# Where the transposes of the expert stage stand among the matmuls: in two runs, or one by one between products of gate and up

**Trace summary.** One profiled execution on the slowest core, in us unless ns is written; L12 is line 12 of the kernel. 1 busy time (PEld: TensorE's weight loads), 2 busy tenths in 40 slices (PEclk: granted clock), 3 DMA queues, 4 the chain that ended last, 5 costly groups with the idle time before them and its releaser, 6 DMA issues.

```text
span 5824.6 us, 137298 instructions
## 1 busy us (share of the span) xinstructions
PE 5600.2 (96%) x34948; PEld 5200.9 (89%) x34949; DVE 2554.7 (44%) x5543; ACT 1839.7 (32%) x3614; POOL 3173.7 (54%) x2320
## 2 busy tenths in 40 slices
PE   8999999999996799999999999999999999999998
PEld 7888888888885799999999999999999999999998
DVE  6888888888887222222222222222222222222222
ACT  3222222222221333333333333333333333333333
POOL 4566556565655455455555555555555555555554
PEclk9999999999998899999999999999999999999999
DMA  2001010101000454555455555545555555454554
GB/s 79 31 27 33 22 33 22 33 22 33 27 29 23 126 108 106 120 106 121 106 122 109 118 110 116 112 106 119 109 114 114 111 117 108 104 122 105 122 110 101
DMA packets 258543, 503.60 MB, mean 86 GB/s; under 512 B 118434, under 2 KB 118691, under 8 KB 249700
## 3 DMA queue, kind: packets, MB, share of 16 engines
q0 software_dynamic: 138640, 287.15, 26.5%
q1 hardware_dynamic: 119764, 214.95, 11.1%
HBM read 320.47 MB, written 181.48 MB: 86 GB/s over the span
## 4 chain that ended last, share of the span: by engine, by line
PE 67%; issue 0%; DMA 0%; ACT 0%; DVE 0%; ACTq 0%; SPq 0%; POOL 0%; POOLq 0%
PE bank L1501 20%; PE bank L1503 20%; PE bank L1502 20%; PE bank L1495 4%; PE bank L1522 3%; DMA slot_b<-slots 0%; DMA xg<-h_rows,slot_b 0%; ACTq L1434 0%; POOL out L1392 0%; DVE xlo L1309 0%; ACT xhi L1448 0%; ACT y L1464 0%; SPq L1264 0%; ACTq L1433 0%; DVE hlo L1319 0%
## 5 line engine op out<-in xcount | busy, mean ns | idle before, releaser
L1501 PE MATMUL bank<-whi,xhi 128*128 x4352 | 1515.1, 348 | 10.4 <-issue 6.0
L1502 PE MATMUL bank<-wlo,xhi 128*128 x4352 | 1467.2, 337 | 0.0
L1503 PE MATMUL bank<-whi,xlo 128*128 x4352 | 1467.1, 337 | 0.0
L1392 POOL DMA_INDIRECT out<-y,slot_b x544 | 866.0, 1592 | 926.3 <-DMA out<-y,slot_b 632.0
L1385 POOL DMA_INDIRECT xg<-h_rows,slot_b x549 | 546.1, 995 | 859.5 <-DMA slot_b<-slots 446.2
L1314 DVE TENSOR_TENSOR hm<-sg,bank 128x384 f32<-128x384 f32 x544 | 301.4, 554 | 1619.5 <-ACT sg L1453 1619.5
L1319 DVE TENSOR_TENSOR hlo<-bank,hhi 128x384 fp32r<-128x384 f32 x544 | 303.3, 558 | 1295.8 <-ACT hhi L1458 1295.8
L1501 PEld LDWEIGHTS bank<-whi,xhi 128*128 128x128 f32 x4352 | 817.3, 188 | 31.6 <-issue 23.0
L1502 PEld LDWEIGHTS bank<-wlo,xhi 128*128 128x128 f32 x4352 | 818.2, 188 | 0.0
L1503 PEld LDWEIGHTS bank<-whi,xlo 128*128 128x128 f32 x4352 | 816.7, 188 | 0.0
L1299 POOL TENSOR_TENSOR wlo<-raw,whi 128x3072 f32 (+1 forms) x128 | 697.1, 5446 | 55.2 <-ACT whi L1427 39.1
(11 more groups left out here) (203 smaller groups left out, 8239.9 us busy)
## 6 DMA issues: line engine op xcount, KB each, us to landing
raw<-in_w_experts SPq DMA_DIRECT2D x66, 2304.0 KB, 9.7
x<-in_x SPq DMA_DIRECT2D x66, 256.0 KB, 2.7
out<-x SPq DMA_DIRECT2D x64, 256.0 KB, 3.1
h_rows<-h SPq DMA_DIRECT2D x64, 256.0 KB, 3.3
slot_b<-slots SPq DMA_DIRECT2D x549, 1.0 KB, 1.7
xg<-h_rows,slot_b POOLq DMA_INDIRECT x549, 3.8
out<-y,slot_b POOLq DMA_INDIRECT x544, 4.8
slots<-pay,posi POOLq DMA_INDIRECT x512, 2.1
```

The lines of the kernel that those rows point to most:

```text
L1392: pool.indirect_dma_start(out_d, bass.IndirectOffsetOnAxis(ap=slot_b[:, j, 0:1], axis=0), y[:, j % 4, :], None, compute_op=ALU.add).then_i ...
L1501: nc.tensor.matmul(out, hi, w_hi[:, bass.ds(at, width)], start=start, stop=False)
L1502: nc.tensor.matmul(out, hi, w_lo[:, bass.ds(at, width)], start=False, stop=False)
L1503: return nc.tensor.matmul(out, lo, w_hi[:, bass.ds(at, width)], start=False, stop=stop)
```

**Starting point.**

| what | before |
|---|---|
| time, median of 3 runs | 5828.95 us (5827.17 to 5830.74) |
| span of the profiled execution | 5824.6 us |
| TensorE matmul (PE) busy | 5600.2 us, 96% |
| VectorE / ScalarE / GpSimd busy | 44% / 32% / 54% |
| chain of waits, share of PE | 67% (no other engine reaches 1%) |
| row transposes (L1495), one | 272 ns from start to end |
| granted TensorE clock, 4000 to 4200 us | 1.00 |
| PE busy in the same 200 us | 199.81 us |
| granted clock, 1000 to 1200 us (first stage) | 0.97 |

**Reference program.**

```python
x = L0_attn_out
x = x + attention(layernorm(x))
x = x + experts(layernorm(x))

def experts(hidden):                 # 8192 tokens, D = 512, F = 384, E = 64, TOP_K = 8
    x = hidden.reshape(-1, D)
    scores = softmax(x @ gate_w.T)
    topk_w, topk_ids = top_k(scores, TOP_K)
    topk_w = topk_w / (topk_w.sum(-1, keepdims=True) + 1e-20)
    sorted_tokens = x[sort_idx // TOP_K]               # rows grouped by expert
    g = ragged_dot(sorted_tokens, w_gate.T, group_sizes)
    u = ragged_dot(sorted_tokens, w_up.T, group_sizes)
    h = silu(g) * u
    out = ragged_dot(h, w_down.T, group_sizes)
    return (unsorted(out) * topk_w[..., None]).sum(axis=1)
```

**Modification.** The transposes are taken out of their two runs and put one by one into gate and up of tile t, each between the second and the third matmul of a product: the three of the SiLU products of tile t - 1 in the first three products, the four of the rows of tile t + 1 in the next four, none in the eighth. Down of tile t - 1 follows gate and up directly. ScalarE and VectorE take their work in the new order: the high and low parts of the SiLU products of tile t - 1, then those of the rows of tile t + 1, then SiLU of tile t. On ScalarE the high part of the SiLU products so comes behind the high parts of the next expert's weights (high_next), which it preceded. Two waits of TensorE that the new order implies are gone. A line that imports functools stands at the head of the file, so that all lines are two further down.

```diff
--- before.py
+++ after.py
@@ -1325,11 +1327,13 @@
             low_weights(dve, 0, DOWN, down_hi, down_split)
 
             def step(t, j):
+                if not is_first(t):
+                    low_h(t - 1, j - 1)
+                low_x(t + 1, j + 1)
                 hidden(t, j)
-                low_x(t + 1, j + 1)
-                low_h(t, j)
 
             run(dve, step, last)
+            low_h(last_tile(dve, last), GROUP - 1)
 
         @block.sync
         def _(sp):
@@ -1468,17 +1472,19 @@
             high_weights(0, *DOWN, down_hi)
 
             def step(t, j):
+                if not is_first(t):
+                    high_h(t - 1, j - 1)
+                high_x(t + 1, j + 1)
                 silu(t, j)
-                high_x(t + 1, j + 1)
                 before, now = beginning(t - 1), beginning(t)
                 if not is_first(t):
                     weigh(t - 1, j - 1)
-                high_h(t, j)
                 high_next(t - 1, before, DOWN, down_hi)
                 high_next(t, now, GU, gu_hi)
 
             run(act, step, last)
             end = last_tile(act, last)
+            high_h(end, GROUP - 1)
             weigh(end, GROUP - 1)
             high_next(end, beginning(end), DOWN, down_hi)
 
@@ -1487,40 +1493,47 @@
             pe.wait_ge(map_there, 32)
             last = last_group(pe)
 
-            def transpose_x(t, j):
+            def transpose_x(t, j, c):
                 j = j % GROUP
-                pe.wait_ge(gathered[j], turns(t, j, GROUP))
-                need(pe, xlo_d, t)
-                for c in range(DC):
-                    last = nc.tensor.transpose(xT_b[:, c * P:(c + 1) * P], xg[:, j, c * P:(c + 1) * P], ident)
-                last.then_inc(XT_p, 1)
-
-            def products(out, parts, weights, at, width, start, stop):
+                if c == 0:
+                    pe.wait_ge(gathered[j], turns(t, j, GROUP))
+                last = nc.tensor.transpose(xT_b[:, c * P:(c + 1) * P], xg[:, j, c * P:(c + 1) * P], ident)
+                if c == DC - 1:
+                    last.then_inc(XT_p, 1)
+
+            def transpose_hidden(t, j, c):
+                if c == 0:
+                    pe.wait_ge(hm_d, t + 1)
+                last = nc.tensor.transpose(hT_b[:, c * P:(c + 1) * P], hm[:, j % 2, c * P:(c + 1) * P], ident)
+                if c == FC - 1:
+                    last.then_inc(HT_p, 1)
+
+            def products(out, parts, weights, at, width, start, stop, between=None):
 
                 (hi, lo), (w_hi, w_lo) = parts, weights
                 nc.tensor.matmul(out, hi, w_hi[:, bass.ds(at, width)], start=start, stop=False)
                 nc.tensor.matmul(out, hi, w_lo[:, bass.ds(at, width)], start=False, stop=False)
+                if between is not None:
+                    between()
                 return nc.tensor.matmul(out, lo, w_hi[:, bass.ds(at, width)], start=False, stop=stop)
 
             def gate_up(t, j):
+
                 ordinal = pe.value_load(field(t, 1), min_val=0, max_val=E - 1)
                 pe.wait_ge(gu_split, ordinal + 1)
                 half = pe.snap((ordinal % 2) * WCOLS)
                 pe.wait_ge(xlo_d, t + 1)
                 need(pe, hm_d, t - 1)
                 b = j % 2
+                between = {FC + c: functools.partial(transpose_x, t + 1, j + 1, c) for c in range(DC)}
+                if not is_first(t):
+                    between |= {c: functools.partial(transpose_hidden, t - 1, j - 1, c) for c in range(FC)}
                 for c in range(DC):
                     x_parts = xhi[:, b, c * P:(c + 1) * P], xlo[:, b, c * P:(c + 1) * P]
-                    for bank, at in ((gate_b[b], 0), (up_b[b], GU_COLS)):
-                        last = products(bank[:, 0:F], x_parts, (whi, wlo), half + (at + c * F), F, c == 0, c == DC - 1)
+                    for i, (bank, at) in enumerate(((gate_b[b], 0), (up_b[b], GU_COLS))):
+                        last = products(bank[:, 0:F], x_parts, (whi, wlo), half + (at + c * F), F, c == 0, c == DC - 1,
+                                        between.get(2 * c + i))
                 last.then_inc(GU_p, 1)
-
-            def transpose_hidden(t, j):
-                pe.wait_ge(hm_d, t + 1)
-                need(pe, hlo_d, t)
-                for c in range(FC):
-                    last = nc.tensor.transpose(hT_b[:, c * P:(c + 1) * P], hm[:, j % 2, c * P:(c + 1) * P], ident)
-                last.then_inc(HT_p, 1)
 
             def down(t, j):
                 ordinal = pe.value_load(field(t, 1), min_val=0, max_val=E - 1)
@@ -1534,17 +1547,19 @@
                     last = products(down_b[b][:, :], h_parts, (whi, wlo), half + (2 * GU_COLS + c * D), D, c == 0, c == FC - 1)
                 last.then_inc(D_p, 1)
 
-            transpose_x(0, 0)
+            for c in range(DC):
+                transpose_x(0, 0, c)
 
             def step(t, j):
                 gate_up(t, j)
-                transpose_x(t + 1, j + 1)
                 if not is_first(t):
                     down(t - 1, j - 1)
-                transpose_hidden(t, j)
 
             run(pe, step, last)
-            down(last_tile(pe, last), GROUP - 1)
+            end = last_tile(pe, last)
+            for c in range(FC):
+                transpose_hidden(end, GROUP - 1, c)
+            down(end, GROUP - 1)
 
 
 def kernel(L0_attn_out, L0_attn_W_write, L0_attn_W_read, L0_attn_W_beta, L0_attn_decay, L0_ffn_gate_w, L0_ffn_w_gate,
```

More of the change, by code:

```diff
@@ L1 @@
+import functools
 import numpy as np
```

**Predicted.** The prediction took TensorE to bound the expert stage; seven transposes a tile would still cost about 0.77 us and ScalarE's new order would fit, so the change summed to near 0: 5831 us, 8 in 10 between 5790 and 5868 us.

**After the run.** Change in run time: +0.46%.

The changed kernel takes 5855.86 us (median of 4 runs, 5853.64 to 5857.75) against 5829.59 us before (median of 4 as well): 1.0046 times as long, 95% interval 1.0032 to 1.0059, so 26.3 us slower.

The account below looks back on a forecast made before the run.

Parts of the forecast that it names:

- TensorE bounds the stage, and no latency is left to hide: Expert stage: TensorE sets the time; gate and up matmuls waited only 10.4 us in all, so reordering can hide nothing.
- Seven transposes cost the same alone as in runs: TensorE, each tile: seven transposes at 0.11 us each, about 0.77 us, stay wherever they stand; net change near 0 over 544 tiles.
- slower case: TensorE: 0.01 us for each of five more places, 27 us; ScalarE late 0.3 us at 64 experts, 19 us; 5875 us; slower 0.33.
- ScalarE's new order should fit, with little to spare: ScalarE: SiLU products' high part behind two 2.1 us weight copies is still ready, needed about 4.9 us after down ends.
- likeliest case of the prediction: Whole kernel: transposes cost the same and ScalarE's order fits, so the change sums to near 0, 5831 us.
- central case: Whole kernel: time within 0.2% of before, 5831 us predicted; chance 0.42.
- a gain that the prediction had ruled out: TensorE: no latency left to hide; a gain needs a lone transpose below 0.11 us; over 0.2% faster had chance 0.25.

**Why the time rose by 26 us, and what the prediction had of it.**

**The main cause.** Call expert tiles the 63 in which ScalarE copies the next expert's gate and up weights, and ordinary tile the median distance from one tile's first gate and up matmul to the next one's. At the expert tiles the high part of the SiLU products now comes too late for TensorE's down matmuls: about 0.72 us a tile, 45.5 us in all between the last matmul of gate and up and the second of down. Two things stand ahead of that high part in ScalarE's list that must fit into the 5.0 us of gate and up with their transposes: the 2.76 us copy, which the change put there, and four register reads of about 0.6 us each between SiLU and the weighing of the output, which push the weighing and so the copy 0.72 us into the tile beyond where they could start. With only the reads moved to an idle place, the changed kernel took 5814.1 us instead of 5855.9 us. With only the high part put behind the copies in the kernel before, it took 5856.1 us instead of 5829.3 us. That this equals the whole change is chance, since its expert tiles lost 22.8 us where those of the change lost 40.9 us. Both are needed: the copy ahead uses up the slack, and the reads overrun it.

**TensorE bounds the stage, and no latency is left to hide.** The first half was right: it is busy for 198 to 200 of 200 us in both kernels. The second half was wrong by some 17 us. It went by 10.4 us of idle time in the row of gate and up's first matmul, and a matmul's record covers a short wait ahead of it. Tile by tile, 478 tiles of the kernel before lost 17.0 us over their median, mostly behind the three transposes that stood ahead of gate and up. The worst kind looks like this in the kernel before (timeline, TensorE; 0.33 us would be the transposes, the other 0.7 us is a wait):

```profile
2494.06 0.49 PE L1522 MATMUL bank<-cst,hm 128*128 128x128 f32 x3
2495.07 0.19 PEld L1501 LDWEIGHTS bank<-whi,xhi 128*128 128x128 f32 x1 [0.76 <-issue]
2495.07 0.44 PE L1501 MATMUL bank<-whi,xhi 128*128 x1 [0.52 <-issue]
```

Most of this is TensorE waiting for its own register read, with which its gate and up begin. The sequencer's records have it: here it ran from 2493.35 to 2494.29, 0.95 us where the median is 0.30 us, and its check and the waits of gate and up follow it up to 2495.02. (One of ScalarE's reads took 0.94 us at that same moment.) Of the 478 tiles, 49 came behind such a read of over 0.45 us, and 13.2 of the 17.0 us lie at these. In the changed kernel the read begins 3.04 us ahead of its tile's first matmul instead of 1.33 us (medians), and 41 slow ones cost nothing there (-0.1 us). So that excess is gone, and it stays (15.5 us) when only ScalarE's order is changed.

**Seven transposes cost the same alone as in runs.** Nearly. Against the kernel before, the ordinary tile went from 7.096 to 7.100 us. That hides two small terms: with the transposes moved into gate and up but kept together it was 7.070 us, so the new place gave 0.026 us (14 us in all) and standing alone took 0.030 us, 6 ns for each of five more places, 16 us in all. The prediction priced this, in its slower case, at 10 ns a place and 27 us. The Trainium skill (TensorE: Matmul & The Clock Gate, LDWEIGHTS) gives a load of a stationary operand as its columns over 1.2 ns, which for 128 columns is an estimate of 107 ns. By that rule a lone transpose would cost no less than one in a run, since the load behind it stands open; the trace agrees, with 108 ns from one transpose to the next in a run, though the record of such a load is longer, 0.14 us. No run tells whether the load or the operand's stream sets the 108 ns. The same page (Part 4: PE-mode transpose) tells of about 275 ns for one in a kernel's context; the 272 ns here agree, and summed they would give too much: what one adds to the time is the 0.11 us distance.

**ScalarE's new order should fit, with little to spare.** This is the step that failed, and the whole rise hangs on it: the likeliest case of the prediction put ScalarE's lateness at nothing. Its slower case gave it 0.3 us at 64 experts, 19 us; it was 0.65 us in the length of an expert tile beyond the kernel before, 40.9 us. The sum left out the reads. It also used 2.1 us for a copy, a mean over two shapes, where the gate and up copy takes 2.76 us and the down copy 1.48 us. Worked out from the trace of the changed kernel, per expert tile: weighing starts 1.01 us into it, the copy at 1.59, the high part at 4.25, the low part at 4.77, and the second matmul of down at 5.95 us where 5.23 us is normal.

**The total.** 5831 us was forecast as the likeliest and 5855.9 us measured, inside the range, on the slower side, which had a chance of 0.33. It is no success of the central case: the rise is the late high part (+40.9 us), less the waits that the new place of the transposes removed (-18.4 us), plus 2.2 us in the ordinary tile. That this lies inside the range is in part luck: the late high part cost about twice the 19 us that the slower case had for it, and a gain that the prediction had ruled out took nearly half of it back. Some 3 us up to the end of the second tile and 3 us at the last one also differ between the two traces and weren't looked into.

**What stays open.** With the transposes inside gate and up but together, the expert tiles lost 17 us less than with lone ones, and the weighing began 0.3 us earlier. The traces tie this to slow reads. ScalarE's reads took more than 0.45 us 220 times in the changed kernel and 185 times in that one, and 62 against 17 of these fell into a tile ahead of an expert tile. In the kernel with transposes together the 17 expert tiles behind a slow read lost 0.83 us each and the other 46 lost 0.33 us each; in the changed kernel 57 of the 63 were behind one. Slow reads in turn go with GpSimd's gather instruction (0.99 us long): of the changed kernel's reads on ScalarE whose first 0.3 us met one, 150 of 213 were slow, and of the others 70 of 1963. The gather waits for the transposes of rows, so lone ones may cost this by shifting it onto the reads. No run moved the gather alone, so this is not shown.

**What to carry to other kernels.**

When an instruction is moved on the bottleneck engine, list everything that the helping engines must do in order between their last fixed point and the result that the bottleneck needs next, with register reads and range checks among it, and sum it for the rare iteration that has extra work. A mean over all iterations hides a deadline that is missed at one tile in eight or nine. Put register reads where the engine would be idle anyway: here that alone was worth 42 us.

**What the runs showed of the hardware.**

- A value read into a register of ScalarE takes 0.28 us in its own record and 0.6 us until the next can begin with its range check; four of them take about 2.3 us, and at the expert tiles 0.72 us of that fell behind the moment from which the next activation could have run. About one read in ten took over 0.45 us, 0.74 to 0.78 us in the mean. The Trainium skill (DMA: Bandwidth & Descriptors, Latency and other measured facts) puts the floor of a tensor_load at about 600 ns. The reads here, which come from SBUF, go below it: the median record is 279 ns, and the 0.6 us are reached only with the check.
- TensorE's reads have a median record of 0.30 us and took up to 1.03 us in the kernel before. A slow one costs only where it begins too late: 13.2 us over 49 tiles when the read began 1.33 us ahead of its matmul, nothing over 41 tiles when it began 3.04 us ahead.
- Slow reads and the gather instruction of GpSimd come together: 150 of the 213 reads of ScalarE that met one took over 0.45 us, of the others 70 of 1963 (changed kernel). This is seen in the traces, not tested.
- The idle column understates short waits of TensorE: at a down matmul that was 0.48 us late, it had 0.20 us.
- A transpose alone between two matmuls costs 6 ns more than in a run, 0.030 us a tile for five more places (0.037 us in the pair of kernels with the weight copy moved ahead).
